# Reordering the preparation of edge lists, the three-way split and the final turn in a graph layer

## The edit

The preparation of the list words is divided: `prepare_positions` (15 steps, which need sources and destinations) runs ahead of the second table, `prepare_weights` (4 steps) behind it; the weights' columns are turned at the start of the second table (`TURN_W = 0`) instead of ahead of it. The split of A in the first body does the middle and low part one quad behind the high part, with a ring of three for the parts. In the node stage TensorE turns `sumT` itself, without ScalarE's copy, and ScalarE issues the loads of x, which SyncE issued before. The core of the diff:

```diff
-    SRC_COLS, OTHER_COLS = range(2 * GROUPS), range(2 * GROUPS, 6 * GROUPS)
+    SRC_COLS, DST_COLS, W_COLS = range(2 * GROUPS), range(2 * GROUPS, 4 * GROUPS), range(4 * GROUPS, 6 * GROUPS)
...
 # SyncE
             store_columns(SRC_COLS)
             sp.wait_ge(at_cast, GROUPS)
             sp.dma_start(at_tab.rearrange("(g p) b -> p g b", p=P), at_all[:, :, :]).then_inc(tab_stored, DMA)
-            store_columns(OTHER_COLS)
+            def load_columns(to, of, n):
+                for pair in range(4):
+                    sp.wait_ge(col_stored[pair], DMA * n)
+                hold(sp, l_loaded, DMA * (n - 1))
+                sp.dma_start(to, of[:, STD * TILES:STD * TILES + PREP]).then_inc(l_loaded, DMA)
+            load_columns(p_src.bitcast(I32), col_src, 1)
+            store_columns(DST_COLS)
+            load_columns(p_dst, col_meta[0], 2)
...
             def load_again(q, slot):
-                hold(sp, parts_ready, q - 1 + QUADS if q >= 2 else 0)
+                hold(sp, part_rest, QUADS + q - 1 if q >= 2 else 0)
...
                             if q + 1 < QUADS:
                                 load_again(q + 1, (q + 1) % 2)
-                            store_again(q, q % 2)
+                            if q > 0:
+                                store_again(q - 1, (q - 1) % 2)
+                        if i == SIZES[0] - 1:
+                            store_again(QUADS - 1, (QUADS - 1) % 2)
...
             def stretch():
-                for pair in range(4):
-                    sp.wait_ge(col_stored[pair], DMA * (6 * GROUPS // 2 // 4))
-                at = STD * TILES
-                sp.dma_start(p_src.bitcast(I32), col_src[:, at:at + PREP]).then_inc(l_loaded, DMA)
-                for a, to in enumerate((p_dst, p_w)):
-                    sp.dma_start(to, col_meta[a, :, at:at + PREP]).then_inc(l_loaded, DMA)
-                steps(sp, QUADS, NODE_RING, store_B, ahead=1)
+                store_columns(W_COLS)
+                load_columns(p_w, col_meta[1], 3)
+                for q in range(TURN_W, QUADS):
+                    store_B(q, q % NODE_RING)
...
 # ScalarE
                         for q in range(i * QUADS // SIZES[0], (i + 1) * QUADS // SIZES[0]):
                             high_again(q, q % 2)
-                            mid_again(q, q % 2)
+                            if q > 0:
+                                mid_again(q - 1, (q - 1) % 2)
...
-            def stage_sum(q, slot):
-                hold(act, back_ready, q - 1)
-                n = chunks_in(q)
-                nc.scalar.copy(sum_now[:, slot % 2, 0:n, :], sumT[:, columns(q)]
-                               .rearrange("p (c n) -> p c n", c=n)).then_inc(sum_staged, 1)
+            def load_x_again(q, slot):
+                hold(act, y_ready, q - NODE_RING + 1)
+                load_nodes(act, xe, q, slot, xe_loaded[slot])
...
             def nodes():
                 act.wait_ge(settled, 1)
-                stage_sum(0, 0)
+                for q in range(NODE_RING):
+                    load_x_again(q, q)
-                def stage_and_scale(q, slot):
-                    if not beyond(q + 1, QUADS):
-                        stage_sum(q + 1, (slot + 1) % NODE_RING)
+                def scale_behind(q, slot):
                     stdev(q, slot)
+                    if not beyond(q + NODE_RING, QUADS):
+                        load_x_again(q + NODE_RING, slot)
                     if not opens(q, [0]):
                         scale(q - 1, (slot - 1) % NODE_RING)
...
 # VectorE
+                for q in range(QUADS):
+                    if q == TURN_W:
+                        copy_columns(W_COLS)
                     dve.wait_ge(xT_back, q + 1)
...
-                second_table()
                 dve.wait_ge(list_base_wide, 1)
                 step(nc.vector.memset(list_base[:, :, LISTS:PREP_LISTS], 0.0))
                 step(nc.vector.tensor_copy(list_base[:, :, 0:LISTS], bias_ps[:, 0:2 * LISTS]
                                            .rearrange("p (a l) -> p a l", a=2)))
-                prepare_lists()
+                prepare_positions()
+                second_table()
+                prepare_weights()
...
                             rest_again(q, q % 2)
-                            low_again(q, q % 2)
+                            if q > 0:
+                                low_again(q - 1, (q - 1) % 2)
...
+            def prepare_weights():
+                dve.wait_ge(l_loaded, 3 * DMA)
+                then(nc.vector.tensor_copy(word(2), by_list(p_w)))
+                after_step(16)
+                then(nc.vector.tensor_tensor(by_list(p_left), by_list(p_w), word(2), ALU.subtract))
+                after_step(17)
+                then(nc.vector.tensor_copy(word(3), by_list(p_left)))
+                after_step(18)
                 then(nc.vector.tensor_tensor(word(4), by_list(p_left), word(3), ALU.subtract))
...
 # TensorE
-            turn_columns(OTHER_COLS)
+            turn_columns(DST_COLS)
+            pe.wait_ge(list_base_ready, 4)
+            nc.tensor.matmul(bias_ps[:, 0:2 * LISTS], ones[0:1, :], list_row_f[:, :, :].rearrange("p a l -> p (a l)"),
+                             start=True, stop=True).then_inc(list_base_wide, 1)
...
-            steps(pe, QUADS, NODE_RING, second_table)
...
+            for q in range(QUADS):
+                if q == TURN_W:
+                    turn_columns(W_COLS)
+                second_table(q, q % NODE_RING)
...
             def turn_back(q, slot):
-                pe.wait_ge(sum_staged, q + 1)
                 hold(pe, y_ready, q - 1)
                 for c in range(chunks_in(q)):
-                    last = nc.tensor.transpose(back_ps[:, slot % 2, c * D:(c + 1) * D], sum_now[:, slot % 2, c, :],
-                                               ident[:, :])
+                    last = nc.tensor.transpose(back_ps[:, slot % 2, c * D:(c + 1) * D],
+                                               sumT[:, (q * 4 + c) * P:(q * 4 + c + 1) * P], ident[:, :])
```

More of the change, by code:

```diff
@@ L71 @@
     xe_loaded: list
-    sum_staged: object
     back_ready: object
@@ L123, in gnn_kernel @@
     HALF = TILES // 2
+    TURN_W = 0
     g_last = GROUPS - 1
@@ L224, in gnn_kernel @@
             .rearrange("p (s c d) -> p s c d", s=NODE_RING, c=4)
-        sum_now = xT_sb
         stats = sb("stats", [P, 2, 4, 6])
@@ L272, in gnn_kernel @@
         a_left = a_room[:, 8 * D:16 * D].rearrange("p (r c d) -> p r c d", r=2, c=4)
-        a_parts = a_room[:, 16 * D:28 * D].bitcast(BF16).rearrange("p (r c k d) -> p r c k d", r=2, c=4, k=3)
+        a_parts = a_room[:, 16 * D:34 * D].bitcast(BF16).rearrange("p (r c k d) -> p r c k d", r=3, c=4, k=3)
         tile_buf = rows[:, :, :, :].rearrange("p r t d -> p (r t d)")
@@ L365, in gnn_kernel @@
         again_loaded = [sem(f"again_loaded{i}") for i in range(2)]
-        A3_stored = [sem(f"A3_stored{i}") for i in range(2)]
+        A3_stored = [sem(f"A3_stored{i}") for i in range(3)]
         l_loaded = sem("l_loaded")
@@ L422, in gnn_kernel @@
         xe_loaded = ld_x
-        sum_staged = sem("sum_staged")
         back_ready = sem("back_ready")
@@ L683, in store_again @@
                 sp.dma_start(A3_rows[:, 4 * q:4 * q + n, :].rearrange("p c (k d) -> p c k d", d=D),
-                             a_parts[:, slot, 0:n, :, :]).then_inc(A3_stored[slot], DMA)
+                             a_parts[:, q % 3, 0:n, :, :]).then_inc(A3_stored[q % 3], DMA)
             def body(k, r, counts, consumes, finishes):
@@ L722, in stretch @@
             def stretch():
-                for pair in range(4):
-                    sp.wait_ge(col_stored[pair], DMA * (6 * GROUPS // 2 // 4))
-                at = STD * TILES
-                sp.dma_start(p_src.bitcast(I32), col_src[:, at:at + PREP]).then_inc(l_loaded, DMA)
-                for a, to in enumerate((p_dst, p_w)):
-                    sp.dma_start(to, col_meta[a, :, at:at + PREP]).then_inc(l_loaded, DMA)
-                steps(sp, QUADS, NODE_RING, store_B, ahead=1)
+                for q in range(TURN_W):
+                    store_B(q, q % NODE_RING)
+                store_columns(W_COLS)
+                load_columns(p_w, col_meta[1], 3)
+                for q in range(TURN_W, QUADS):
+                    store_B(q, q % NODE_RING)
                 sp.wait_ge(prep_ready, PREP_STEPS)
@@ L737, in stretch @@
                 main_stretch(sp, body)
-            def load_x_again(q, slot):
-                hold(sp, y_ready, q - NODE_RING + 1)
-                load_nodes(sp, xe, q, slot, xe_loaded[slot])
             def store_out(q, slot):
@@ L758, in nodes @@
             def nodes():
[L759 to L766, removed]
+                steps(sp, QUADS, NODE_RING, store_out, ahead=1)
                 all_stored(sp, o_stored, extra=OUT_EXTRA)
@@ L982, in high_again @@
                 act.wait_ge(again_loaded[slot], rounds(q, slot, 2, DMA) + DMA)
-                hold(act, A3_stored[slot], rounds(q, slot, 2, DMA))
```

(89 more changed lines are left out.)

## What the kernel has to compute

```python
def layer(x, src, dst, edge_weight, W1, b1, W2, b2):
    x_i = x[src] * edge_weight[:, None]
    x_j = x[dst]
    h = relu(concat([x_i, x_j], axis=1) @ W1 + b1)
    messages = h @ W2 + b2
    out = zeros_like(x).at[dst].add(messages)
    return layernorm(x + out, axis=-1, eps=1e-5)
```

## Baseline

| what | before |
|---|---|
| median of 3 runs (lowest to highest) | 3140.23 us (3139.39 to 3143.2) |
| profiled execution: its time, its span | 3133.75 us, 3132.0 us |
| PE busy | 2641.3 us (84%) |
| VectorE (DVE) busy | 2493.6 us (80%) |
| ScalarE (ACT) busy | 1926.8 us (62%) |
| GpSimd (POOL) busy, without issue | 2205.2 us (70%) |
| GpSimd idle before its gathers, of that issue | 782.2 us, 692.7 us |
| HBM traffic | 223 GB/s over the span |

### Its profile

The page is one execution under the profiler, slowest core; times in us unless marked ns, Lnnn a source line. Parts: engine busy times, 40 slices in busy tenths (PEclk is TensorE's granted clock), DMA queues, the critical chain, the costliest instruction groups (busy, mean ns, idle before and its releaser), DMA issues.

```text
span 3132.0 us, 94008 instructions
## 1 busy us (share of the span) xinstructions
PE 2641.3 (84%) x32625; PEld 2445.6 (78%) x32625; DVE 2493.6 (80%) x7262; ACT 1926.8 (62%) x4119; POOL 2205.2 (70%) x2344
## 2 busy tenths in 40 slices
PE   6644889898998988888998989888988989889883
PEld 5433888888888888888888888888888888888872
DVE  3755888888888888787888888888888888877766
ACT  4433666666666666666666666666666666666667
POOL 2734677777777777777777777777777777777760
PEclk8755999999999999899999999999999999998995
DMA  8756788888887888787888888888887888878865
GB/s 243 258 156 189 217 241 226 225 244 234 225 226 224 224 246 237 220 238 219 227 230 222 229 242 228 224 236 224 239 227 215 232 236 239 223 221 221 228 180 163
DMA packets 905734, 702.97 MB, mean 224 GB/s; under 512 B 199319, under 2 KB 865173, under 8 KB 905166
## 3 DMA queue, kind: packets, MB, share of 16 engines
q10 hardware_dynamic: 405127, 309.72, 32.6%
q1 hardware_dynamic: 426695, 236.89, 29.5%
q0 software_dynamic: 73472, 150.62, 18.1%
HBM read 656.49 MB, written 40.41 MB: 223 GB/s over the span
## 4 chain that ended last, share of the span: by engine, by line
DVE 40%; PE 21%; issue 12%; POOL 11%; DMA 5%; ACT 4%; ACTq 4%; SPq 3%; DVEq 2%; POOLq 0%
POOL rows L847 11%; DVE arrays L1206 9%; DVE arrays L1409 7%; DVE spare L1361 5%; PE bank L1749 4%; PE bank L1687 4%; DVE arrays L1399 4%; PE bank L1773 4%; ACTq L1023 4%; DVE arrays L1195 3%; DVE arrays L1391 3%; PE bank L1762 3%; PE bank L1677 2%; DVE spare L1349 2%; DVE arrays L1358 1%
## 5 line engine op out<-in xcount | busy, mean ns | idle before, releaser
L847 POOL DMA_INDIRECT rows<-A_tab,src_now x2296 | 2188.1, 953 | 782.2 <-issue 692.7
L1206 DVE SCALAR_TENSOR_TENSOR arrays<-rows,meta_now,bank 128x128 f32<-128x128 f32 x2296 | 615.1, 337 | 38.4 <-issue 38.4
L1409 DVE SCALAR_TENSOR_TENSOR arrays<-bank,spare,arrays 128x128 f32<-128x128 f32 x1550 | 434.5, 340 | 259.0 <-PE bank L1749 244.4
L1687 PE MATMUL bank<-arrays 128*128 128x64 f32 x4592 | 613.1, 291 | 25.4 <-DVE sumT L1216 15.2
L1749 PE MATMUL bank<-spare,arrays 128*128 128x128 bf16 x9300 | 609.4, 224 | 12.3 <-DVE arrays L1409 9.8
L1687 PEld LDWEIGHTS bank<-arrays 128*128 128x128 f32 x4592 | 586.4, 207 | 33.0 <-issue 21.9
L1749 PEld LDWEIGHTS bank<-spare,arrays 128*128 128x128 bf16 x9300 | 573.9, 101 | 19.8 <-issue 15.9
L979 ACT ACTIVATE arrays<-arrays 128x1024 f32<-128x1024 f32 x287 | 302.9, 1056 | 460.3 <-DVE arrays L1206 447.5
L1773 PE MATMUL bank<-arrays 128*128 128x128 f32 x3100 | 460.4, 294 | 74.6 <-ACT arrays L1016 74.5
L1773 PEld LDWEIGHTS bank<-arrays 128*128 128x128 f32 x3100 | 400.8, 202 | 84.3 <-issue 81.2
L1010 ACT COPY arrays<-bank 128x512 f32<-128x512 f32 (+1 forms) x403 | 229.1, 569 | 299.6 <-PE bank L1762 266.4
(11 more groups left out here) (156 smaller groups left out, 2849.2 us busy)
## 6 DMA issues: line engine op xcount, KB each, us to landing
spare<-A_tab ACTq DMA_DIRECT2D x372, 768.0 KB
arrays<-slot_tab SPq DMA_DIRECT2D x372, 256.0 KB
rows<-A_tab,src_now POOLq DMA_INDIRECT x2296
at_row<-at_tab SPq DMA_DIRECT2D x574, 64.0 KB
b_part<-B_tab SPq DMA_DIRECT2D x574, 48.0 KB
spare<-A_tab ACTq DMA_DIRECT2D x62, 192.0 KB
B_tab<-arrays SPq DMA_DIRECT2D x24, 384.0 KB, 2.9
A_tab<-spare SPq DMA_DIRECT2D x24, 384.0 KB, 3.0
```

The source lines that it names most:

```text
L847: nc.gpsimd.indirect_dma_start(out=rows[:, slot, t, :], out_offset=None, in_=A_tab, in_offset=bass.IndirectOffsetOnAxis(ap=src_now[:, slot ...
L1206: last = nc.vector.scalar_tensor_tensor(out=hid[:, slot % 2, t, :], in0=rows[:, slot, t, :], scalar=meta_now[:, slot % RING, 1, t:t + 1], ...
L1409: last = nc.vector.scalar_tensor_tensor(out=here, in0=a_ps[:, j, :], scalar=slot_w[:, r, 4 * q + j:4 * q + j + 1], in1=here, op0=ALU.mult, ...
L1687: last = nc.tensor.matmul(win_ps[:, 0:WINDOW], hid[:, slot % 2, t, :], onehot[:, slot, t, :], start=(t == 0), stop=(t == TILES - 1))
```

## Expected

GpSimd's gather stream was taken to bound the kernel; node stage 14 us and first body 12 us less, before the edges 5 us more, made 21 us less, 3118 us, 3103 to 3130 in 8 of 10 cases.

## On the chip

The kernel needs nearly the same time, 0.29% less.

The change takes 3130.81 us (median of 11 runs, 3127.74 to 3135.35), against 3140.10 us of the kernel before (11 runs, 3136.90 to 3145.64). The ratio is 0.9971, 95% interval 0.9963 to 0.9980: 9.1 us faster, in an interval of 6 to 12. The forecast was 21 us.

A forecast was written before the change was run, and what follows sets the result against it.

The forecast's parts named there:

- What bounds the kernel: Whole kernel: GpSimd's gather stream, 2019 gathers in 2530 us from 500 to 3030 us; time is won only where it stands still.
- The split in the first body: First body: pipelining removes VectorE's 0.68 us waits, load latency shows more; 1.5 us less per block over 8 blocks, 12 us less.
- The node stage: Closing stage, 25 quads: without ScalarE's copy but with an input load of some 0.4 us, 2.4 us a quad, 14 us less.
- The load that joins ScalarE's queue: Node stage: an input load of some 0.4 us joins ScalarE's work, counted within the 2.4 us a quad.
- Ahead of the edge blocks: Before the edges: the 6.71 us wait is replaced, not removed; second table starts about 18 us later; 5 us more.
- The loss that the forecast feared most: Second table, on a slow clock and behind the weights' stores, runs 25 us later, split's gain lost: 3151 us; slower given 0.05.
- The sum: Whole kernel: 14 + 12 - 5 = 21 us less, about 3118 us.

## Review

### Why the prediction was wrong

The kernel became 9.1 us faster where 21 were forecast. The main cause of the gain is the reordered three-way split of the first body, worth about 12 us; the node stage at the end added about 5 us, and the preparation ahead of the edge blocks took about 7 us back. The forecast was right on the first, had the last a little too small, and was far off on the node stage.

**What bounds the kernel: right.** The forecast said that time is won only where GpSimd's gathers stand still. From 500 to 3030 us the changed kernel issues 2014 gathers in 2530 us, 1.26 us each with issue, against 2019 before. What the diff edits lies outside that stretch, and the two parts undone or made alone (the split, the node stage) moved the total time by about what they moved in their stretches.

**The split in the first body: right in mechanism and size.** The forecast was 12 us less: VectorE's 0.68 us waits for the middle part go, and part of that comes back as load latency behind a store. The stretch from VectorE's first product on gathered rows to the end of GpSimd's last long wait, at the start of the second body, fell from 150.8 to 139.2 us. VectorE's waits for the middle part, 16.9 us, went, and its waits for the high part, which comes behind the load, rose from 26.7 to 33.6 us: 10.0 of the 11.6 us. With the split alone put back to its old order, the kernel took 3139.41 us beside 3134.61 of the kernel before: its ratio to the kernel before went from 0.9971 to 1.0009, 12 us.

**The node stage: the step that failed.** The forecast said 2.4 us a quad (512 nodes) and 14 us less, from ScalarE's work without the copy. The stage fell by 5.1 us, from 80.5 to 75.4. Two terms were off. The forecast took 3.0 us a quad for the kernel before, where additions of x came every 2.88 us (3056.17 to 3125.30 in 24 steps), which makes 2.9 us in all. The larger part is the pace of the change: additions came every 2.68 us (3061.91 to 3126.19 in 24 steps) and not every 2.4, which makes 6.7 us. The forecast summed the work of ScalarE and never counted how long an output slot is held: from the addition through statistics, root and scaling to the landing of the store. There are four slots. The slot of quad 0, filled at 3061.91, was free at 3071.61, 9.70 us later, which alone would still allow 2.4 us a quad; quad 4 held the same slot for 11.56 us. The longer life comes in part from the waits themselves: ScalarE scales a quad behind the root of the next one, whose addition waits for a slot too, so that the scaling began 5.82 us after the addition in quad 4 (3071.61 to 3077.43), 4.70 us in quad 0. VectorE waited 11.3 us in ten additions for stores to land. In the kernel before no such wait shows, since the copy and the turn behind it (15.9 us of waits) paced the quads more slowly.

Two runs settle this. With the node stage of the change put alone into the kernel before, the gain was 5.6 us. With eight output slots in the changed kernel the waits for stores were gone, additions came every 2.17 us, the stage took 62.9 us and the kernel 3114.86 us beside 3134.61 of the kernel before, 14 us less than the change by the ratios. The load that joins ScalarE's queue was not the bound either: with eight slots VectorE paces a stretch of the stage at 2.09 us a quad, with the load's issue of 0.43 us in each.

A store of one quad landed 2.6 us after its issue (median of 24). The Trainium skill, page "DMA: Bandwidth & Descriptors", section "Anatomy of one DMA — SWDGE (gpsimd) path", puts most of the fixed time of a transfer that GpSimd issues into the write receipt: the semaphore can only move once the last byte is confirmed in the target memory. The stores here are issued by SyncE. The trace agrees in so far as a slot comes free at the landing, 2.6 us after the issue, and not with the issue, which took 0.37 us; how much of the 2.6 us is receipt it does not show.

**Ahead of the edge blocks: right sign, under-sized.** The forecast said that VectorE's wait for columns is replaced and not removed, and 5 us more. The first product on gathered rows came 7.0 us later, at 186.61 instead of 179.65 us. The list positions now wait for the destinations' columns to be stored and read back. The forecast put the end of that at about 88 us at the earliest, from the 86.24 us at which VectorE's old wait ended; but that wait ended with the landing of the first of four stores of these columns, and the read back needs all four. SyncE issued it at 90.23 us, and the positions started at 93.82 us, after a wait of 11.57 us where the old wait was 6.71. The second table's first subtraction then came 19.5 us later instead of 18, and the last step of preparation ended 6.4 us later (165.95 against 159.55). With only the positions moved behind the second table the ratio to the kernel before went from 0.9971 to 0.9955, 5 us better in intervals that overlap; single traces give 4.9 us, counted from VectorE's first copy of the destinations' columns to the first product. Counted so, the first product still came 3.4 us later than in the kernel before. The share of the new order of column stores and loads in that was not isolated.

The loss that the forecast feared most, a second table that runs 25 us later on a slow clock, did not come: it began 19.5 us later and took no longer, 47.1 us from its first subtraction to its last instruction on VectorE (115.16 to 162.30), before 47.0 (95.66 to 142.69), and the split kept its gain.

**The sum.** -11.6, -5.1 and +7.0 give -9.7 us; the medians give -9.1. The forecast was -12, -14 and +5, and its total was 1 us off its own sum, as 3140 less 21 is 3119 and not 3118. In the profiled pair the gather stream and its drain, which the diff does not touch, were 10.8 us longer in the changed kernel, so the profiled spans hide the gain (3132.0 and 3133.1). The timed runs do not bear that out as a cost of the change. How much of it is chance in single executions was not tested.

### What to carry to other kernels

When a copy is taken out of a pipeline, count how long each ring slot is held, from its first write to the landing of the store that frees it, and divide by the number of slots: here a slot was held 9.7 us at first and 11.6 us once the additions waited for slots, four slots gave 2.68 us a quad, and eight slots brought 14 us more. Work moved forward to fill a wait must not depend on the data that the wait is for: the list positions, moved ahead of a table of 47 us, waited 11.57 us for the same columns, stored and read back, and TensorE and ScalarE ran nothing while VectorE worked them off (93.8 to 107.1 us). Where one engine's queue is the bound for most of the span, look for the gain where that queue stands still, and read it there: the reordered split brought 12 us with the same work.

### What the runs showed of the hardware that was not expected

An issue of a load on ScalarE's queue costs less than its duration. In the kernel with eight output slots, at 3067.30 us, a 0.43 us issue began with the 0.30 us square root still listed as running, and the scaling began at 3067.78, with only about 0.2 us of idle time. The forecast had added some 0.4 us in full.

With eight output slots the loads and stores of the node stage moved faster than with four, 204 GB/s against 171, while the median store took longer to land, 3.2 against 2.6 us. VectorE did not wait for the longer landing.
